# One wide row per token through the expert sort, with blocks that finish the output themselves

### What does this kernel compute?

```python
h = _layernorm(x) * (1 + ca) + sa
x = x + ga * attention(h)
h = _layernorm(x) * (1 + cb) + sb                 # hidden rows, 4096 x 128
logits = h @ gate_w                               # 32 experts
ids, scores = argmax(logits), sigmoid(max(logits))
xs = h * scores
order = argsort(ids)
g, u = grouped_mm(xs[order], routed_gate_w), grouped_mm(xs[order], routed_up_w)
d = grouped_mm(silu(g) * u, routed_down_w)
x = x + gb * (shared_swiglu(h) + d[argsort(order)])
```

### Which lines change?

`x_all` and `xs_all` become one array `tok` of 385 floats a token: the residual (C_BASE), the scaled row (C_XS), the token's number (C_NUM) and the second gate (C_GATE). The scatter moves these wide rows, one step later, after the shared expert's part has been added. A block multiplies its result by the gate, adds the base, and scatters straight to the output. The first block of each of the 32 experts has a fixed place and fixed weights, and computes the activation already transposed (weights stationary); 16 more blocks are always run for what overflows, as before, up to 31 in all. Blank rows for all 33 fixed regions are stored at once at the start, from a tile in the space of the last weights; the tails of overflow blocks are blanked by copies in DRAM. The sort has 25 chained steps instead of 14.

```diff
@@ SP queue, start (after the inputs and the shared weights)
-            sp.dma_start(sorted_rows[E * CAP:E * CAP + P, :], blank[:, :]).then_inc(spare_kept, 16)
+            sp.dma_start(sorted_rows[0:(E + 1) * P].rearrange("(f p) d -> p f d", p=P),
+                         blank.unsqueeze(1).broadcast_to([P, E + 1, ROW])).then_inc(blank_kept, 16)
             for e in range(0, E, 8):
                 if e == E - 8:
                     sp.wait_ge(rows_full, NB // 2)
                     sp.wait_ge(w_made, 3)
+                    sp.wait_ge(blank_kept, 16)
                 sp.dma_start(w_gu[:, e:e + 8, 0:F], ...
@@ SP queue, blocks
+            def load_rows(b, row):
+                if b.k >= RING:                                  # RING = 8
+                    o = b + -RING
+                    sp.wait_ge(unsorted[o.k % 4], o.turn(4, 16, 16))
+                sp.dma_start(rows_in[:, b.k % RING], sorted_rows[row, :]).then_inc(rows_in_s[b.k % RING], 16)
+            def blank_tails(first, end):
+                for row in row_starts(mybir.EngineType.SP, tail_row, first - E, end - first):
+                    sp.dma_start(sorted_rows[bass.ds(row, P)], sorted_rows[0:P]).then_inc(tails_kept, 16)
...
-            for b in range(NB):
-                sp.dma_start(base_tiles[:, b].rearrange("p (j d) -> p j d", j=TILES), routed_tok[:, b]
-                             ).then_inc(final_in[b], 16)
...
-                sp.dma_start(out_tok[:, b], x_all[:, b]).then_inc(stored, 16)
@@ GpSimd
     def scatter(b, j):
             pool.wait_ge(pos_done, b.k + 1)
+            bk, before = product_of("down", b)
+            pool.wait_ge(q_out[bk], before + 1)
...
-                    in_=xs_all[:, b.k, j], in_offset=None).then_inc(scattered, 16)
+                    in_=tok[:, b.k, j], in_offset=None).then_inc(scattered, 16)
     def step(b):
-                if in_range(b + -3, NB):
-                    scatter(b + -3, 0)
+                if in_range(b + -4, NB):
+                    scatter(b + -4, 0)
...
             pool.wait_ge(ids_made, 1)
+            pool.wait_ge(blank_kept, 16)
             batches(step)
     def block_step(b):
-                    nc.gpsimd.tensor_copy(ids_out[:, r:r + 1], rows_in[:, r, D:ROW].bitcast(I32)).then_inc(ids_kept, 1)
...
-                        out=routed_rows, ...
+                        out=out_rows,
+                        out_offset=bass.IndirectOffsetOnAxis(ap=rows_in[:, o.k % RING, C_NUM:C_NUM + 1].bitcast(I32), axis=0),
@@ TensorE
     def expert_up(b):
+                if b.k < E:
+                    for n in range(2 * FC):
+                        last = nc.tensor.matmul(to[:, n * P:(n + 1) * P], w_gu[:, b.k, n * P:(n + 1) * P], rows_t[:, b.k % 2],
+                                                start=True, stop=True)
+                    last.then_inc(c_gfull, 1)
+                else:
+                    nc.tensor.matmul(to[:, :], rows_t[:, b.k % 2], w_gu_flat[:, bass.ds(...)], ...)
     def block_step(b):
-                if in_part(b + -1):
+                if in_part(b + -1) and (b + -1).k >= E:
                     act_turned(b + -1)
@@ VectorE
     def shared_out(b):
-                V.tensor_tensor(sh_gated[:, :, :], ..., gate_rows[...], ALU.mult).then_inc(q_out[bk], 1)
-                V.tensor_tensor(x_all[:, b.k], x_all[:, b.k], sh_gated[:, :, :], ALU.add).then_inc(base_done, 1)
+                V.tensor_tensor(shared, shared, tok[:, b.k, :, C_GATE:C_GATE + D], ALU.mult).then_inc(gated, 1)
+                V.tensor_tensor(base, base, shared, ALU.add).then_inc(q_out[bk], 1)
     def block_step(b):
+                    V.tensor_tensor(dest, r_silu[:, b.k % 2], RU[b.k % 3][:, F:2 * F], ALU.mult).then_inc(c_act, 1)
+                o = b + -2
...
+                    V.tensor_tensor(rows_out[:, o.k % 4], RD[o.k % 2][:, 0:D], row[:, C_GATE:C_GATE + D], ALU.mult
+                                    ).then_inc(c_mul, 1)
+                    V.tensor_tensor(rows_out[:, o.k % 4], rows_out[:, o.k % 4], row[:, C_BASE:C_BASE + D], ALU.add
+                                    ).then_inc(c_dout, 1)
```

More of the change, by code:

```diff
@@ L41 @@
 BLOCKS_PER_LOAD = 8
-POOL_SUMS = [3, 6]
-DVE_SUMS = [b for b in range(NB) if b not in POOL_SUMS]
+RING = 8
 CAP = TOKENS + P
-ROW = D + 1
+C_BASE, C_XS, C_NUM, C_GATE = 0, D, 2 * D, 2 * D + 1
+ROW = C_GATE + D
 GAMMA = float(D) ** -0.5
@@ L154, in block_program @@
         pos_all = sb("pos_all", [P, NB, TILES], I32)
-        blank = sb("blank", [P, ROW])
         minus_half = sb("minus_half", [P, TILES])
         HALF_DOWN = E // 2 * FC * D
-        arena = sb("arena", [P, HALF_DOWN + 10 * 1024])
+        arena = sb("arena", [P, HALF_DOWN + 9 * 1024])
         w_down_flat = arena[:, 0:E * FC * D]
@@ L230, in block_program @@
         used_blocks = sb("used_blocks", [1, 1], I32)
-        blank_row = sb("blank_row", [1, E], I32)
+        tail_row = sb("tail_row", [1, P], I32)
+        tail_col = sb("tail_col", [P, 1])
+        open_col = sb("open_col", [P, 1])
+        past_first = sb("past_first", [P, TILES])
+        started = sb("started", [P, E])
+        own_count = sb("own_count", [P, 1])
+        left_col = sb("left_col", [P, 1])
+        level = sb("level", [P, 1])
+        one_col = sb("one_col", [P, 1])
         sh_tanh = sb("sh_tanh", [P, 2, T // 2])
@@ L252, in block_program @@
         wmod_sb = carve(6 * D)
+        blank = carve(ROW)
         w_rep = carve(3, D)
-        base_tiles = w_gu_flat[:, 0:NB * T].rearrange("p (b n) -> p b n", b=NB)
         ident = tab[:, C_ID:C_ID + P]
@@ L276, in block_program @@
         s_down_w = [sem(f"s_down_w{n}") for n in range(E // 8)]
-        blank_made = sem("blank_made")
-        spare_kept = sem("spare_kept")
-        blank_kept = [sem(f"blank_kept{n}") for n in range(4)]
         ids_made = sem("ids_made")
         consts_made = sem("consts_made")
-        CONSTS = 6
+        CONSTS = 7
         pool_consts = sem("pool_consts")
@@ L291, in block_program @@
         rows_out_done = sem("rows_out_done")
+        value_gates = sem("value_gates")
         w_made = sem("w_made")
@@ L321, in block_program @@
         expert_done = sem("expert_done")
-        blank_rows_done = sem("blank_rows_done")
+        blank_made = sem("blank_made")
+        blank_kept = sem("blank_kept")
+        tails_kept = sem("tails_kept")
         tanh_done = sem("tanh_done")
@@ L325, in block_program @@
         gated = sem("gated")
-        base_done = sem("base_done")
         scattered = sem("scattered")
-        rows_in_s = [sem(f"rows_in_s{n}") for n in range(4)]
-        ids_kept = sem("ids_kept")
+        rows_in_s = [sem(f"rows_in_s{n}") for n in range(RING)]
+        c_mul = sem("c_mul")
         c_tfull = sem("c_tfull")
@@ L339, in block_program @@
         unsorted = [sem(f"unsorted{n}") for n in range(4)]
[L340 to L345, removed]
         BT = bank[0:2]
@@ L351, in block_program @@
         BR = bank[7]
+        RT = bank[0:2]
+        RU = bank[2:5]
+        RD = bank[5:7]
+        RA = bank[7]
         logits = BR[:, 0:TILES * E].rearrange("p (j e) -> p j e", e=E)
@@ L366, in blocks @@
             part[:] = PARTS[0:2]
-            for k in range(PARTS[0] - 1, PARTS[1] + 2):
+            for k in range(PARTS[0] - 3, PARTS[1] + 3):
                 step(At(k))
             if eng is not nc.tensor:
-                eng.wait_ge(expert_done, 3)
+                eng.wait_ge(expert_done, EXPERT_STEPS)
             used = eng.value_load(used_blocks[0:1, 0:1], min_val=0, max_val=BLOCKS)
@@ L375, in blocks @@
                     part[:] = PARTS[n:n + 2]
-                    for k in range(PARTS[n] - 1, PARTS[n + 1] + 2):
+                    for k in range(PARTS[n] - 3, PARTS[n + 1] + 3):
                         step(At(k))
@@ L385, in in_range, with overflow, row_starts @@
             return 0 <= b.k < n
[L387 to L391, removed]
-                skip_runtime_bounds_check_because="DVE makes them from counts of at most TOKENS rows in E experts")
[L393 to L401, removed]
+        def overflow(b):
+            return b.k - E
+        def row_starts(engine, rows, b, n):
+            _, starts = nc.values_load_multi_w_load_instructions(
+                rows[0:1, b:b + n], engines=[engine], min_val=0, max_val=(E + 1) * CAP - P,
+                skip_runtime_bounds_check_because="DVE makes them from counts of at most TOKENS rows in E experts")
+            return starts
         def layer_norm_turn(b, n):
@@ new lines, in blank_tails, with load_overflow @@
+            def blank_tails(first, end):
+                for row in row_starts(mybir.EngineType.SP, tail_row, first - E, end - first):
+                    sp.dma_start(sorted_rows[bass.ds(row, P)], sorted_rows[0:P]).then_inc(tails_kept, 16)
+            def load_overflow(first, end):
+                sp.wait_ge(tails_kept, 16 * (end - E))
+                for k in range(first, end, 4):
+                    n = min(4, end - k)
```

(156 more changed lines are left out.)

125 lines of the change are left out of this document (61 added, 64 removed).

### What does the profiler show before the change?

The page is one execution under the profiler, slowest core; times in us unless marked ns, Lnnn a source line. Parts: engine busy times, 40 slices in busy tenths (PEclk is TensorE's granted clock), DMA queues, the critical chain, the costliest instruction groups (busy, mean ns, idle before and its releaser), DMA issues.

```text
span 295.9 us, 5447 instructions
## 1 busy us (share of the span) xinstructions
PE 244.3 (83%) x1384; PEld 177.7 (60%) x1384; DVE 191.8 (65%) x611; ACT 116.6 (39%) x343; POOL 140.2 (47%) x199
## 2 busy tenths in 40 slices
PE   1688999999999999999998562999999999995000
PEld 1345758697887969788886351566565666663000
DVE  3554798999999999978888840344444444452194
ACT  2014455443635245462713302455454555552000
POOL 0332552416548274544427420165666667666070
PEclk9999999999999999999999865799999999999555
DMA  6999995000000000003701293233222222221477
GB/s 158 289 336 349 349 324 158 2 1 11 28 9 21 9 18 21 18 21 102 220 0 50 68 135 66 61 94 95 72 74 65 61 63 70 55 57 36 140 227 213
DMA packets 39962, 30.69 MB, mean 104 GB/s; under 512 B 4652, under 2 KB 36408, under 8 KB 39928
## 3 DMA queue, kind: packets, MB, share of 16 engines
q1 hardware_dynamic: 35640, 25.28, 30.3%
q0 software_dynamic: 2560, 4.22, 4.8%
q10 hardware_dynamic: 1728, 0.79, 1.9%
HBM read 21.79 MB, written 9.54 MB: 106 GB/s over the span
## 4 chain that ended last, share of the span: by engine, by line
PE 58%; DVE 9%; POOL 9%; DMA 8%; issue 8%; SPq 4%; ACT 1%; POOLq 0%; DVEq 0%
PE bank L672 9%; PE bank L876 8%; PE bank L761 7%; POOL routed_rows L600 6%; PE bank L715 6%; PE bank L693 6%; PE bank L893 3%; PE bank L773 3%; PE bank L702 3%; DMA sorted_rows<-xs_all,pos_all 2%; PE bank L733 2%; PE bank L679 2%; DMA x_all<-in_L_attn_x 2%; DVE w_gu L1371 2%; SPq L424 2%
## 5 line engine op out<-in xcount | busy, mean ns | idle before, releaser
L600 POOL DMA_INDIRECT routed_rows<-xs_all,ids_out x48 | 47.0, 978 | 29.2 <-issue 12.4
L1355 DVE TENSOR_TENSOR xs_all<-xs_all,bank 128x256 f32<-128x256 f32 x48 | 20.2, 421 | 56.5 <-ACT xs_all L1068 55.6
L876 PE MATMUL bank<-w_gu,xs_all 128*128 x96 | 52.5, 629 | 2.4 <-ACT xs_all L1063 1.7
L893 PEld LDWEIGHTS bank<-arena,xs_all 128*128 128x128 f32 x192 | 26.9, 190 | 25.7 <-issue 25.5
L550 POOL TENSOR_TENSOR arena<-arena 128x512 f32<-128x512 f32 x16 | 20.2, 1265 | 37.7 <-issue 31.1
L559 POOL DMA_INDIRECT sorted_rows<-xs_all,pos_all x32 | 32.3, 1009 | 10.7 <-issue 6.8
L672 PE MATMUL bank<-arena,w_qk 128*128 128x512 f32 x64 | 33.6, 628 | 1.1 <-ACT arena L935 0.9
L761 PE MATMUL bank<-ht,w_sgu 128*128 128x256 f32 x128 | 33.3, 384 | 1.2 <-DVE sh_act_t L1244 1.2
L1068 ACT ACTIVATE xs_all<-bank 128x256 f32<-128x256 f32 x48 | 18.4, 384 | 34.2 <-PE bank L876 34.2
L893 PE MATMUL bank<-arena,xs_all 128*128 x192 | 29.4, 276 | 1.2 <-DVE xs_all L1362 1.2
L715 PEld LDWEIGHTS bank<-arena 128*128 128x128 f32 x160 | 21.3, 191 | 7.2 <-issue 6.5
(11 more groups left out here) (121 smaller groups left out, 458.7 us busy)
## 6 DMA issues: line engine op xcount, KB each, us to landing
w_gu<-in_L_ffn_routed_gate_w SPq DMA_DIRECT2D x4, 1024.0 KB, 11.4
w_gu<-in_L_ffn_routed_up_w SPq DMA_DIRECT2D x4, 1024.0 KB, 11.9
xs_all<-sorted_rows SPq DMA_DIRECT2D x48, 64.5 KB, 1.9
x_all<-in_L_attn_x SPq DMA_DIRECT2D x8, 256.0 KB, 5.4
w_gu<-routed_rows SPq DMA_DIRECT2D x8, 256.0 KB, 4.8
out<-x_all SPq DMA_DIRECT2D x8, 256.0 KB, 2.8
sorted_rows<-blank SPq DMA_DIRECT2D x21, 64.5 KB, 2.3
sorted_rows<-blank ACTq DMA_DIRECT2D x12, 64.5 KB, 3.8
```

Source lines behind the costliest of these rows:

```text
L600: nc.gpsimd.indirect_dma_start(out=routed_rows, out_offset=bass.IndirectOffsetOnAxis(ap=ids_out[:, r:r + 1], axis=0), in_=rows_out[:, r], ...
L876: nc.tensor.matmul(bank[2 + b.k % 2][:, :], rows_t[:, b.k % 2], w_gu_flat[:, bass.ds(at[b.k] * (2 * F // (FC * D)), 2 * F)], start=True, s ...
L893: last = nc.tensor.matmul(bank[6 + b.k % 2][:, 0:D], r_act_t[:, b.k % 2, ch], w_down_flat[:, bass.ds(at[b.k] + ch * D, D)], start=(ch == 0 ...
L1355: V.tensor_tensor(r_act[:, b.k % 2], r_silu[:, b.k % 2], bank[2 + b.k % 2][:, F:2 * F], ALU.mult).then_inc(c_act, 1)
```

### How fast was the old version?

| | us |
|---|---|
| time, median of 3 runs (lowest to highest) | 299.86 (296.42 to 300.3) |
| span of the profiled execution | 295.9 |
| PE, DVE, POOL, ACT busy | 244.3, 191.8, 140.2, 116.6 |

### Did it help?

The edit cost 7.3% of the run time.

The changed kernel takes 320.77 us (median of 4 runs, 319.02 to 324.0) against 298.83 us before (the median with a fourth run): a ratio of 1.073, 95% interval 1.065 to 1.080. Some executions of one and the same kernel are a few per cent longer than the rest, at a lower granted clock, and the ratio leaves out the one of 324.0 us. The profiled execution of the changed kernel took 319.02 us, with a span of 317.2 us.

A forecast was written before the change was run, and what follows sets the result against it. TensorE was taken to bound the blocks and to be over 90% busy through the batches, so a late start is not regained. Sum: 299.9 + 24 + 3 - 5 - 20 = 302 us, range 292 to 313.

The forecast's parts named there:

- a late start: Before the batches: GpSimd waits for the 6.5 MB blank store, landing at about 38 us; pipeline 23 to 25 us late.
- passage and batches: Passage to blocks grows 1 to 2 us, as the last scatter awaits the shared expert's sum; batches perhaps as much; +3.
- cheaper blocks: First 32 blocks: two activation transposes go, gate and up take about 0.88 us; about 6 us saved, entered as -5.
- the end: After the blocks: read-back of 5.04 us and 16 us of sums and stores go, some 20 us; last scatter's wait remains.
- the ring of eight loaded rows: In the blocks: rows held until the block's scatter has landed can eat some of the 6 us gain; no size given.
- the longer holds of banks: In the batches: banks held longer may add as much as the passage's 1 to 2 us.
- a store at 226 GB/s: At the start: blank store takes 28.8 us, batches start ten microseconds later still, 312 us; slower by over 2%: 0.34.

### Why was the prediction wrong?

The forecast was 302 us, about no change, as a sum of four terms: a late start (+24 us), passage and batches (+3), cheaper blocks (-5) and the end (-20). Measured: 320.77 us, 7% slower than before. In the profiled executions the terms were +26.8, +5.4, +4.1 and -15.0.

**The main cause of the slower kernel is GpSimd's wait for the blank store before its first batch.** The store of 6.5 MB, queued behind the inputs, lands at 38 us, and nothing of the batches can begin without GpSimd's part of the layer norm: the first rotary product came at 45.0 us instead of 18.2. With nothing changed but the place of this wait (at the first scatter, which is what needs the blanks) the kernel took 293.9 us instead of 320.8, 2.1% less than before the change (1.5 to 2.7%). The forecast had this mechanism and the landing at 38 us right. It gave the first layer norm, transposition and projection 4 us behind the landing; the trace shows 7.0 us up to the rotary product.

The Trainium skill (DMA: Bandwidth & Descriptors, "Rules for kernel authors") advises to issue a DMA early, compute, and wait on its semaphore late. The trace agrees: the same store, waited for late, took 25.1 us from issue to landing and cost no time that can be seen (first rotary product at 17.5 us).

**The step that failed is the blocks.** The forecast counted TensorE's work for a first block, 0.11 + 0.88 + 0.44 us, and took the ring of eight loaded rows for something that "can eat some of it". The count was right: wherever rows are at hand a first block takes 1.45 us. But a slot is now held until its block's result has landed in the output. One slot that the trace shows from load to load was held for 15.4 us: 2.3 us up to the transposition of its rows, 7.0 us from there to the down product, with three more blocks transposed in between, 2.4 us to the issue of the scatter and 3.7 us to its landing. Eight slots make that 1.92 us a block; 1.98 us were measured. The gain of 5 us became a loss of 4.1 us. With 16 slots and the wait still at the start the kernel took 305.8 us, 15.0 us less, and the blocks 79.1 us instead of 95.9, against 91.8 us before the change. The forecast named the lifetime of a slot and did not sum it.

That the blocks then gain 12.7 us on the kernel before, and not 5, is a second miss of this term: TensorE was idle for 6.3 of the 91.8 us before and is for 2.6 of the 79.1 us with 16 slots, and its busy time fell by 9.0 us, from 85.5 to 76.5, where the forecast had counted about 6. The other 3 us were not looked into.

**The end was mis-sized.** The read-back and the final sums went as forecast, but 7.8 of the former 22.8 us remain where the forecast left 2.8, since it took the last scatter's landing for the end. What ends last is GpSimd's closing drain, 6.6 us behind its last instruction; with the optional blocks and their skip left out the end still took 7.8 us. It stood in the kernel before as well (a drain record up to 295.7 us, 6.7 us behind the end of GpSimd's last addition), but there the last stores landed at the same moment, at 295.5 us. The term was -15.0 instead of -20.

**Batches and passage** grew by 5.4 us, not 3. Two added ranking steps of 0.18 and 0.17 us, with their gaps about 0.4 us in each of eight batches on a busy VectorE, would make an estimated 3 us of it; neither that nor the longer holds of banks, the forecast's own reason, was tested.

The four misses, 2.8 + 2.4 + 9.1 + 5.0 us, make the 19.3 us between the forecast's +2 and the measured +21.3 of the spans. The way to a slower time that the forecast thought strongest, a store at 226 GB/s, did not happen: it landed when forecast.

### What carries over to other kernels?

A wait belongs at the first instruction that needs what it waits for: put ahead of an in-order queue's other work, it holds all of that, here 26.9 us for a store that nothing needed before the first scatter. When a buffer is made to live longer, sum its whole round (issue, landing, computation, write, landing) and divide by the number of slots before counting any gain of the engine that it feeds; two edits, one wait and one constant, turned a kernel 7% slower than its predecessor into one 8% faster. And look for what ends last after the last transfer, once the work that hid it is gone.

### What did the runs show that had not been expected?

GpSimd ends the program with a drain that runs for 6.6 us behind its last instruction (6,618 ns in the changed kernel, 6,615 to 6,622 with the wait moved, with 16 slots and with both, 6,942 with the optional blocks left out), while those of the other engines take 8 to 17 ns in the same kernels. It came out about the same whether that last instruction was an indirect DMA or, as in the kernel before, an addition. What it does in that time, and what would shorten it, stays open.

The large store did not disturb what ran beside it: with the wait moved, the first rotary product came at 17.5 us (18.2 us before the change) and the batches took 152.4 us, as they do when the store has landed ahead of them (152.6 us), though the DMA engines moved about 240 to 360 GB/s beneath them for most of the first 60 us.
